# Graph-convolution and expert-FFN kernel: each edge chunk gathered once, landings counted by SyncE, weight transfers issued by ScalarE

### Which function is being tuned?

```python
# x: 6250 x 512 float32; 106250 edges (100000 drawn, 6250 self loops), sorted by dst
def _gcn_conv(x, edge_index, W, b):
    xw = x @ W.T
    row, col = edges with one more loop for each node
    deg = segment_sum(ones, col); dinv = rsqrt(deg)
    msgs = (dinv[row] * dinv[col])[:, None] * xw[row]
    return segment_sum(msgs, col) + b

h = _gcn_conv(_layernorm(x), edges, W, b)
x = x + gelu(batch_norm(h)) + _layernorm(x)
x = x + ffn(_layernorm(x))     # 16 routed experts (top 4), 2 shared ones, 512 -> 256 -> 512
```

### What was edited?

The tables now give each tile `mid` (the first chunk that it gathers), `hi`, the ring offset, `col` (the column of its shared chunk) and `cnt` (that chunk's step in the ring). Where a tile's first chunk is the last of the tile before, and both have two chunks or more, it isn't gathered again; PE reads it from the ring with a selection matrix of its own (`edge_sel`, one for each tile, empty where nothing is shared). Counts are no longer made even, so the steps in all are the 831 chunks, filled up to a multiple of 16. DVE's and PE's loops go by one chunk instead of two. SP waits for each pack of gathers and counts it as landed. After the first two experts all weight loads and stores of the gather stage are issued by ACT between its tiles. The table of ranges takes more DVE operations on rows of 49 values.

```diff
 sync:
+            sp.sem_inc(s_landed, CPAD)
+            with sp.Fori(0, groups) as g:
+                for q in range(RING // PACK):
+                    sp.wait_ge(s_gather[q], g * 16 * PACK + 16 * PACK)
+                    sp.sem_inc(s_landed, PACK)
 gpsimd, for each pack q of group g:
                     pool.wait_ge(s_sel, CPAD + g * RING + (q + 1) * PACK)
                     for k in range(q * PACK, (q + 1) * PACK):
                         pool.indirect_dma_start(rows[:, k, :], None, ytab, ...).then_inc(s_gather[q], 16)
-                    if q >= LAG_PACKS or not first:
-                        pool.wait_ge(s_gather[(q - LAG_PACKS) % (RING // PACK)], ...)
-                        pool.sem_inc(s_landed, PACK)
 vector, tile(t):
-                with dve.Fori(lo, hi, 2) as c:
+                nc.vector.tensor_scalar(edge_sel[:, t % 2], iota16, tbase[:, t], dst_f[:, col], ALU.add, ALU.is_equal).then_inc(s_edge, 1)
+                with dve.Fori(mid, hi) as c:
                     dve.wait_ge(s_consumed, s + 2)
-                    nc.vector.tensor_copy(idx[:, bass.ds(slot, 2)], src_i[:, bass.ds(c, 2)])
-                    for q in range(2):
-                        nc.vector.tensor_scalar(sel[:, bass.ds(slot + q, 1), :], ...).then_inc(s_sel, 1)
+                    nc.vector.tensor_copy(idx[:, bass.ds(slot, 1)], src_i[:, bass.ds(c, 1)])
+                    nc.vector.tensor_scalar(sel[:, bass.ds(slot, 1), :], ...).then_inc(s_sel, 1)
 tensor, gather_sum(t):
-                nc.tensor.matmul(agg_b[par][:, :], zero16[:, 0:P], zero16[:, 0:D], start=True, stop=False)
-                with pe.Fori(lo, hi, 2) as c:
-                    pe.wait_ge(s_landed, s + 2)
-                    for q in range(2): two matmuls; then_inc(s_consumed, 1)
+                pe.wait_ge(s_edge, t + 1)
+                pe.wait_ge(s_landed, first + 1)
+                two matmuls of edge_sel[:, par] with the rows of slot first % RING
+                with pe.Fori(mid, hi) as c:
+                    pe.wait_ge(s_landed, s + 1)
+                    two matmuls; then_inc(s_consumed, 1)
 scalar:
+            def tile_then_load(t, j):
+                finish_tile(t, j)
+                act.wait_ge(s_wused, t)
+                load_raw(t + 1, 1 - j)
+            def tile_then_store(e, j):
+                finish_tile(e + SPLIT_FROM - 1, j)
+                act.wait_ge(s_wlo, e + 1)
+                act.dma_start(wtab[e], wspl[:, j, :]).then_inc(s_wst[j], 16)
+                load_raw(e + 2, j)
```

More of the change, by code:

```diff
@@ L49 @@
 MAX_FROM, SPLIT_FROM = 2, 29
-assert ROUTED_SB % 2 == 0 and SHARED == 2 and EXPERTS % 2 == 0 and T == 2 * SHARED_SB - 1 and SHARED_SB % 2 == 1 and KH * D == WL and 2 * (SPLIT_FROM - (MAX_FROM + NE + 1)) > LAG and SPLIT_FROM + NE <= T
+assert ROUTED_SB % 2 == 0 and SHARED == 2 and EXPERTS % 2 == 0 and T == 2 * SHARED_SB - 1 and SHARED_SB % 2 == 1 and KH * D == WL and SPLIT_FROM % 2 == 1 and MAX_FROM == 2 and SPLIT_FROM >= MAX_FROM + NE + 4 and SPLIT_FROM + NE + 2 == T
 assert GROUPS == 4 and 2 * RB <= 512
-assert CPAD >= CHUNKS + RING - 1 and NB % 2 == 0 and T == GRP * GRP
+assert CPAD >= CHUNKS + RING and CPAD % RING == 0 and NB % 2 == 0 and T == GRP * GRP
 def gnn_ffn(nc, x, src_cols, dst_cols, dst_rows, w_t, b_cols, gamma_cols, beta_cols, gate_t, w1, b1_cols, w2, b2, out):
@@ L78, in gnn_ffn @@
         dst_f = sb("dst_f", [P, CPAD], F32)
+        edge_sel = dst_i[:, 0:P].bitcast(F16).rearrange("p (a n) -> p a n", a=2)
         wspl = sb("wspl", [P, 2, 4 * WL], F16)
@@ L99, in gnn_ffn, with ring_slot @@
         rcol = sb("rcol", [T, 8], F32)
-        def even_slot(slot):
-            return nc.s_assert_within(slot, 0, RING - 2, skip_runtime_bounds_check_because="the count of steps is even")
+        def ring_slot(slot):
+            return nc.s_assert_within(slot, 0, RING - 1, skip_runtime_bounds_check_because="a remainder by RING")
         rcol_i = sb("rcol_i", [T, 2], I32)
-        rrow = sb("rrow", [1, 8, T], F32)
-        tab = sb("tab", [1, 3, T], I32)
+        tab = sb("tab", [1, 5, T], I32)
         tot = sb("tot", [1, 8], F32)
@@ L138, in gnn_ffn @@
         hst = sb("hst", [P, KD, T, 6], F32)
+        rrow = hst[0:1, :, :, :].rearrange("p k t s -> p (k t s)")[:, 0:10 * T].rearrange("p (a t) -> p a t", a=10)
         hmv = sb("hmv", [P, KD, 2], F32)
@@ L339, in gnn_ffn @@
         s_sel = sem("s_sel")
+        s_edge = sem("s_edge")
         s_gather = [sem(f"s_gather{k}") for k in range(RING // PACK)]
@@ L377, in _ @@
             sp.dma_start(gate[:, :, :], gate_t.rearrange("(k p) e -> p k e", p=P)).then_inc(s_gate, 16)
-            def load_raw(e, j):
-                sp.dma_start(wraw[:, j, 0, :].rearrange("p (k n) -> p k n", k=KD), w1[bass.ds(e, 1)].rearrange("e (k p) n -> p (e k) n", p=P)).then_inc(s_wraw[j], 16)
-                sp.dma_start(wraw[:, j, 1, :].rearrange("p (k n) -> p k n", k=KH), w2[bass.ds(e, 1)].rearrange("e (k p) n -> p (e k) n", p=P)).then_inc(s_wraw[j], 16)
             for j in range(2):
[L385 to L401, removed]
+                sp.dma_start(wraw[:, j, 0, :].rearrange("p (k n) -> p k n", k=KD), w1[j].rearrange("(k p) n -> p k n", p=P)).then_inc(s_wraw[j], 16)
+                sp.dma_start(wraw[:, j, 1, :].rearrange("p (k n) -> p k n", k=KH), w2[j].rearrange("(k p) n -> p k n", p=P)).then_inc(s_wraw[j], 16)
+            sp.wait_ge(s_tab, 1)
+            groups = sp.value_load(toti[0:1, 0:1], min_val=1, max_val=T * CPAD // RING)
+            sp.sem_inc(s_landed, CPAD)
[3 more added lines that the diff above has]
+                    sp.sem_inc(s_landed, PACK)
             sp.wait_ge(s_hmv, 1)
@@ L524, in _ @@
             pool.wait_ge(s_ytab, 1)
-            pool.sem_inc(s_landed, CPAD)
-            def gathers(g, first):
+            with pool.Fori(0, groups) as g:
                 for q in range(RING // PACK):
@@ L531, in gathers @@
                         pool.indirect_dma_start(rows[:, k, :], None, ytab, bass.IndirectOffsetOnAxis(ap=idx[:, k:k + 1], axis=0)).then_inc(s_gather[q], 16)
-                    if q >= LAG_PACKS or not first:
-                        pool.wait_ge(s_gather[(q - LAG_PACKS) % (RING // PACK)], (g + 1 if q >= LAG_PACKS else g) * 16 * PACK)
-                        pool.sem_inc(s_landed, PACK)
[L537 to L542, removed]
             pool.wait_ge(s_bnv, 1)
@@ L694, in _ @@
             link(nc.vector.tensor_scalar(rcol[:, 3:4], rcol[:, 2:3], 1.0, None, ALU.add))
[L695 to L699, removed]
@@ L700, in _ @@
-            link(nc.vector.tensor_copy(rcol[:, 4:5], rcol_i[:, 1:2]))
-            nc.vector.tensor_tensor(rcol[:, 3:4], rcol[:, 2:3], rcol[:, 4:5], ALU.add).then_inc(s_rcol, 1)
-            dve.wait_ge(s_rrow, 1)
-            link(nc.vector.tensor_copy(rrow[:, 0:3, :], rt_ps[0:1, 256:256 + 3 * T].rearrange("o (a t) -> o a t", a=3)))
-            link(nc.vector.tensor_copy(tot[:, 0:1], rt_ps[0:1, 256 + 3 * T:257 + 3 * T]))
-            link(nc.vector.tensor_tensor(rrow[:, 2, :], rrow[:, 2, :], rrow[:, 0, :], ALU.subtract))
@@ L707, in _ @@
-            link(nc.vector.tensor_scalar(rrow[:, 2, :], rrow[:, 2, :], float(CPAD), None, ALU.add))
+            nc.vector.tensor_tensor(rcol[:, 3:4], rcol[:, 3:4], rcol[:, 1:2], ALU.max).then_inc(s_rcol, 1)
+            dve.wait_ge(s_rrow, 1)
+            lo, hi, cnt, many, share, run_a, run_b, mid, off, col = (rrow[:, i, :] for i in range(10))
+            link(nc.vector.tensor_copy(rrow[:, 0:2, :], rt_ps[0:1, 256:256 + 2 * T].rearrange("o (a t) -> o a t", a=2)))
+            link(nc.vector.tensor_tensor(cnt, hi, lo, ALU.subtract))
@@ new lines, in _ @@
+            link(nc.vector.tensor_scalar(many, cnt, 2.0, None, ALU.is_ge))
+            link(nc.vector.memset(share, 0.0))
+            link(nc.vector.tensor_tensor(share[:, 1:T], hi[:, 0:T - 1], lo[:, 1:T], ALU.subtract))
+            link(nc.vector.scalar_tensor_tensor(share[:, 1:T], share[:, 1:T], 1.0, many[:, 1:T], ALU.is_equal, ALU.mult))
+            link(nc.vector.tensor_tensor(share[:, 1:T], share[:, 1:T], many[:, 0:T - 1], ALU.mult))
+            link(nc.vector.tensor_tensor(run_a, cnt, share, ALU.subtract))
@@ new lines, in _ @@
+            link(nc.vector.tensor_copy(col, run_a))
+            src_r, dst_r, step = run_a, run_b, 1
+            while step < T:
+                link(nc.vector.tensor_copy(dst_r[:, 0:step], src_r[:, 0:step]))
+                link(nc.vector.tensor_tensor(dst_r[:, step:T], src_r[:, step:T], src_r[:, 0:T - step], ALU.add))
+                src_r, dst_r, step = dst_r, src_r, 2 * step
+            link(nc.vector.tensor_copy(tot[:, 0:1], src_r[:, T - 1:T]))
+            link(nc.vector.tensor_tensor(mid, lo, share, ALU.add))
@@ L708, in _ @@
+            link(nc.vector.tensor_tensor(off, src_r, col, ALU.subtract))
+            link(nc.vector.scalar_tensor_tensor(off, off, float(CPAD), mid, ALU.add, ALU.subtract))
+            link(nc.vector.scalar_tensor_tensor(col, lo, float(1 - CPAD), share, ALU.add, ALU.mult))
```

(86 more changed lines are left out.)

### What does the profiler show before the change?

The page is one execution under the profiler, slowest core; times in us unless marked ns, Lnnn a source line. Parts: engine busy times, 40 slices in busy tenths (PEclk is TensorE's granted clock), DMA queues, the critical chain, the costliest instruction groups (busy, mean ns, idle before and its releaser), DMA issues.

```text
span 2856.8 us, 56178 instructions
## 1 busy us (share of the span) xinstructions
PE 2147.6 (75%) x13415; PEld 1360.4 (48%) x13416; DVE 1641.4 (57%) x4004; ACT 888.4 (31%) x1823; POOL 1463.3 (51%) x1596
## 2 busy tenths in 40 slices
PE   7416766767777666767588708699999999988887
PEld 7402433433333333333466602376767767655554
DVE  8663444443334444443588799456566666657666
ACT  8360101111010000100377600254544545533333
POOL 1227777777777777777244400233333333256665
PEclk9998888889887778888655555799999999999999
DMA  6077888887778888887244420565565555578887
GB/s 214 25 250 249 253 268 265 261 259 235 223 221 267 282 285 281 277 288 244 89 162 160 171 95 0 198 197 187 194 199 193 187 195 195 180 234 264 267 255 240
DMA packets 238023, 607.62 MB, mean 213 GB/s; under 512 B 31664, under 2 KB 50992, under 8 KB 233264
## 3 DMA queue, kind: packets, MB, share of 16 engines
q0 software_dynamic: 104960, 344.02, 39.1%
q1 hardware_dynamic: 96608, 193.88, 19.5%
q10 hardware_dynamic: 36432, 69.48, 6.8%
HBM read 471.98 MB, written 135.27 MB: 213 GB/s over the span
## 4 chain that ended last, share of the span: by engine, by line
PE 43%; issue 15%; DVE 15%; DMA 12%; POOL 9%; DVEq 3%; ACT 2%; POOLq 1%; ACTq 0%; SPq 0%; PEldq 0%
PE bank L1451 10%; PE bank L1469 10%; DMA arena<-ytab,idx 8%; PE bank L1325 7%; PE bank L1341 5%; POOL arena L531 4%; PE bank L1438 4%; DMA arena<-btab,idx 3%; DVE arena L1072 2%; POOL arena L624 2%; POOL r L552 2%; PE bank L1290 2%; PE bank L1509 1%; DVE sel L749 1%; PE bank L1429 1%
## 5 line engine op out<-in xcount | busy, mean ns | idle before, releaser
L531 POOL DMA_INDIRECT arena<-ytab,idx x896 | 870.0, 971 | 367.8 <-issue 175.4
L1325 PE MATMUL bank<-arena,sel 128*128 x1792 | 543.1, 436 | 310.3 <-POOLq L535 265.9
L1325 PEld LDWEIGHTS bank<-arena,sel 128*128 x1792 | 186.1, 104 | 642.5 <-issue 573.8
L747 DVE COPY idx<-src_i x448 | 86.0, 192 | 669.9 <-PE bank L1325 606.1
L1451 PE MATMUL bank<-big 128*128 128x256 f16 (+1 forms) x3792 | 437.6, 273 | 13.6 <-issue 12.3
L1451 PEld LDWEIGHTS bank<-big 128*128 128x128 f16 x3792 | 370.0, 98 | 91.2 <-issue 21.0
L1469 PE MATMUL bank<-big 128*128 128x512 f16 x1296 | 297.4, 379 | 0.5 <-DVE big L1007 0.5
L1147 ACT ACTIVATE agg_ts<-bank 128x512 f32<-128x512 f32 x49 | 29.3, 597 | 825.2 <-PE bank L1334 825.2
L595 POOL DMA_INDIRECT big<-xntab,idx x220 | 211.1, 959 | 125.7 <-POOL idx L591 89.1
L591 POOL COPY idx<-wraw 128x2 int32 (+1 forms) x110 | 20.2, 183 | 489.6 <-DVE big L997 331.2
L624 POOL DMA_INDIRECT arena<-btab,idx x196 | 202.1, 1031 | 119.2 <-DVE arena L1072 64.4
(11 more groups left out here) (248 smaller groups left out, 2796.2 us busy)
## 6 DMA issues: line engine op xcount, KB each, us to landing
btab<-big ACTq DMA_DIRECT2D x108, 512.0 KB, 4.6
wraw<-in_w SPq DMA_DIRECT2D x72, 512.0 KB, 6.9
wtab<-wspl SPq DMA_DIRECT2D x18, 1024.0 KB, 5.2
big<-wtab SPq DMA_DIRECT2D x18, 1024.0 KB, 5.0
arena<-ytab,idx POOLq DMA_INDIRECT x896, 3.8
big<-in_x SPq DMA_DIRECT2D x7, 1792.0 KB, 18.5
ytab<-arena SPq DMA_DIRECT2D x49, 256.0 KB, 2.0
yself<-ytab ACTq DMA_DIRECT2D x49, 256.0 KB
```

The costliest lines, as they stand in the source:

```text
L531: pool.indirect_dma_start(rows[:, k, :], None, ytab, bass.IndirectOffsetOnAxis(ap=idx[:, k:k + 1], axis=0)).then_inc(s_gather[q], 16)
L1325: mm = nc.tensor.matmul(agg_b[par][:, :], w, rows_flat[:, bass.ds(slot * (2 * D) + (2 * q + part) * D, D)], start=False, stop=False)
```

### What were the times without the change?

| what | value |
|---|---|
| time, median of 3 runs | 2844.28 us (2843.64 to 2854.05) |
| span of the profiled execution | 2856.8 us (no other time of that execution is recorded) |
| first and last chunk gather begin | 191.6 and 1358.0 us |
| busy share of the span | PE 75%, DVE 57%, POOL 51%, ACT 31% |
| window 800 to 1000 us: PE, DVE, POOL busy; DMA share | 139.41, 83.88, 148.63 us of 200; 0.82 |

### What did the forecast say?

The prediction took POOL's gathers to bound the kernel where the change acts: 2844 - 82 (fewer gathers) + 4 (later first gather) + 2 = 2768 us. The range was 2738 to 2812 us in 8 cases of 10.

### Did it help?

The kernel needs nearly the same time, 0.48% less.

The changed kernel takes 2834.42 us, median of 10 runs (2827.47 to 2843.43), against 2847.98 us for the kernel before on the same chip (10 runs, 2843.64 to 2856.81): a ratio of 0.9952, 95% interval 0.9937 to 0.9968. It is faster by 0.5%, some 14 us, where 76 us were forecast (2844 to 2768). The profiled execution spans 2836.5 us, 20.3 us less than before.

What follows compares the result with a forecast made beforehand.

Steps and rivals of the forecast that it cites:

- 64 gathers fewer: POOL's gather stage: gathers fall from 896 to 832, at 1.25 to 1.30 us each worth 80 to 83 us.
- shorter waits for free slots: Ring in the gather stage: slots freed sooner may add some 10 us of gain.
- PE needs about 19 us a tile: PE per tile: 17 chunks, 12 us, plus 4.5 us for projection with its wait, with transposes and loads about 19 us.
- the other engines keep below POOL's new pace: All tiles: POOL needs about 21.4 us a tile; DVE's loop 0.69 us a chunk, 12 us before statistics and weight work.
- POOL bounds the kernel where the change acts: Gather stage: 896 gathers from 191.6 to 1358.0 us, 1.30 us each, set the time.
- the loss at the start: Before the first gather: the longer table of ranges delays it, taken as 4 us.
- POOL's own counting of landings cost next to nothing: POOL's pauses: 176 ended by landings, 0.305 us each, against 0.307 us where it waits for nothing.
- The rival that was priced: Rows queue on ACT behind weights, PE waits about 4 us in 34 tiles: 2902 us; slower by over 0.5%, chance 0.05.
- PE's own loop: PE's loop per chunk: half of 1.02 plus some 0.19 us; PE's tile called close to POOL's pace of 21.4 us.

Runs made afterwards that it cites:

- both edits: Changed kernel with DVE's table loads and weight work ahead of a tile's last two chunks, and PE's loop by pairs: 2800.61 us, 0.9825 of the kernel before.
- the narrow split: DVE splits only the last 128 of 1024 weight columns, in the changed kernel with DVE reordered and PE by pairs: 2779.97 us, 0.9733 of the kernel before.

### Why was the prediction wrong?

It gave 2768 us (2738 to 2812) and faster with a chance of 0.89; measured were 2834.42 us, faster by 0.5% only.

- That 64 gathers fewer are worth 80 to 83 us, all on the path: the count and the price are right (832 gathers, 1.25 us each), but the gain stays only where POOL goes on setting the pace. It did not: POOL's time beyond 1.25 us a gather rose from 47.7 to 112.7 us, so 65 of 80 us came back as waits for selections. The 10 us or so of shorter waits for free slots did not come either.
- That PE needs about 19 us a tile: this step failed first. The loop over one chunk was priced as half of the matmul time of a pair plus the pair's 0.19 us of loop, 0.70 us. It takes 0.88 to 1.05 us, where a pair takes 1.21: the matmuls fell from 1.02 to 0.59 us a turn, the rest of the turn did not fall (0.19 before, 0.29 to 0.46 after). PE's tile became 22.8 to 24.6 us instead of 19, above POOL's 21.3. The kernel before with PE's loop by one chunk alone took the same time as before (ratio 1.0001): a tile took PE 22.6 us there, and POOL's 18.2 gathers 22.8.
- That the other engines keep below POOL's new pace, judged from sums of DVE's work (12 us and its statistics): the sum was not the limit, its place was. Between the last chunk that DVE fills for a tile and the first of the next (statistics, table loads, the shared chunk's selection) lie about 5 us, 7.0 to 8.1 with splits. They come right behind PE's 6.8 to 7.3 us between tiles, and the ring has 16 slots for 17 chunks, so it runs empty; a longer ring was not tried. In the changed kernel with PE's loop by pairs PE waited 184.3 us for landings and the time was 0.9968 of before. With DVE's table loads and weight work moved to where the ring is full, and nothing else, it was 0.9955, with both edits 0.9825.
- That POOL bounds the kernel where the change acts, read from one average over the stage: true for tiles 2 to 28 (22.8 to 23.2 us a tile for 18.2 gathers), not for tiles 29 to 46, 25.28 us a tile for 18.4 gathers that need 23.0. There the change brought 0.5 us a tile. Of the 2.3 us above 23.0 some 1.2 are gathers that DVE's weight splits stretch (1012 ns in the mean instead of 946), so POOL itself needs longer there; the others are waits. With the weights' split cut to an eighth on DVE, the kernel before itself took 0.9947 of its time, and its gathers there 947 ns.
- Taken rightly: the loss at the start (4 us forecast, 5.6 measured), and that POOL's own counting of landings cost next to nothing (POOL's pause between two gathers is 0.30 us with it and without it). The rival that was priced, the next tile's own rows late behind weights on ACT's queue, does not show: no wait of PE for them stands in the trace. PE's own loop, which set the pace, was named only as "close" and had no price among the rivals.

So the main cause: fewer gathers lowered POOL's need to 21.3 us a tile, but the finer PE loop (0.88 to 1.05 us a chunk) and DVE's pause at the tile's end each hold a tile at 22.5 to 23.7 us in tiles 2 to 28. This is shown: either one mended alone leaves 0.9968 and 0.9955 of the time before, both mended give 21.3 to 21.6 us a tile and 0.9825. In tiles 29 to 46 DVE's weight splits are a part of what holds the pace, by stretching POOL's gathers: 1.2 us a tile come back when the splits are narrow. The other 2.4 us above 21.3 there are open.

### What carries over to other kernels?

When a change lowers the load of the engine that sets the pace, work out the next bound in each stage from a row of that stage, and price a finer loop by the distance of its turns, not by a share of the coarser turn. In a ring about as long as a tile, pauses of producer and consumer at a tile's end add up: fixed work per tile belongs where the ring is full, not behind the last slots. If one repair brings nothing, try it together with the repair of the second bound before it is dropped.

### What did the runs show of the hardware that was not expected?

**The same loop costs more in one place of the program than in another.** PE's single-chunk turn has the same matmuls everywhere, and in the changed kernel it takes 0.88 to 0.93 us in tiles 1 to 20 and in every second tile later, and 1.05 us in the others, which a copy of the same code serves (0.59 us of matmuls with 0.46 instead of 0.29 to 0.33 us of issue ahead, in the timeline above). Why was not tried.

**The granted clock rose with the finer loop.** Windows from 600 to 850 us: busy time of PE, weight loads, DVE, ACT and POOL with counts, then the granted clock, the DMA share and GB/s; the kernel before, then the same with PE by single chunks.

```profile
600.00:850.00 250.00, 179.26 (x839) 92.63 (x839) 93.02 (x359) 26.16 (x66) 188.58 (x200) 0.89 0.77 233
```

```profile
600.00:850.00 250.00, 179.16 (x833) 86.90 (x832) 90.89 (x359) 26.16 (x66) 188.07 (x199) 0.98 0.77 232
```

PE is busy equally long. By pairs it ran quickly and then waited up to 3.8 us for landings, and the mean clock is 0.89 of 2.4 GHz; by single chunks its matmuls are spread with pauses of 0.3 us, and it is 0.98. In the changed kernel with PE's loop by pairs, two chunks take 1.03 us where the granted clock is 1.00 (2.4 GHz), and 1.86 us right behind a wait of 3.21 us, where it is 0.50 (1.2 GHz). The Trainium skill, "TensorE: Matmul & The Clock Gate", section "What's actually happening", has a gate with these two levels set by recent activity; the trace agrees, 0.89 against 0.98 for the same work. It gave nothing back here, as PE was not the bound of that kernel.

**DVE's splits stretch POOL's gathers.** From 900 to 1240 us, the kernel with both edits, then the same with the narrow split:

```profile
L519 POOL DMA_INDIRECT arena<-ytab,idx x228 | 228.2, 1001 | 108.7 <-DVE sel L744 65.7 <-issue 43.0
```

```profile
L519 POOL DMA_INDIRECT arena<-ytab,idx x239 | 226.4, 947 | 114.5 <-DVE sel L744 68.5 <-issue 46.0
```

The mean falls from 1001 to 947 ns, and over the whole span the longest gather from 1717 to 1217 ns, with DVE's splits an eighth as wide. The waits for selections do not fall (65.7 and 68.5 us).

Only one of the split's two operations does it. The first reads the weights and writes the high half; the second reads the weights and the high half and writes the low one. In the kernel with both edits the 8 gathers that lie beside the first alone take 942 to 948 ns, and the 14 beside the second alone 1675 to 1687 ns. The changed kernel shows the same, DVE's second operation and POOL's gather:

```profile
1075.29 1.28 DVE L765 SCALAR_TENSOR_TENSOR wspl<-wraw,wex_s,wspl 128x1024 f16<-128x1024 f32 x1
```

```profile
1075.72 1.68 POOL L519 DMA_INDIRECT arena<-ytab,idx  x1 [0.30 <-issue]
```

The Trainium skill, "SBUF — State Buffer", section "SBUF: two separate sides", says that DVE and GpSimd share a pair of ports as an exclusive lock, and that a DVE operation with two SBUF inputs takes it against a GpSimd operation that reads SBUF (the gather reads its row numbers, `idx`, there). The trace agrees for the second operation, 1675 to 1687 ns against 946; that the lock is the cause was not tested by itself.
